# Scaling and scattering an expert's output by halves, and another order for the last group's routing

## What was changed

VectorE scales the second half of y as soon as its product is complete and then the first half; each half has its own semaphore and its own scatter. TensorE computes the whole second half before the first (before: in turns, chunk by chunk). GpSimd keeps the column of each put in a register instead of moving indices through two buffers, so two of three small copies for each item go; `sb("room_ahead_of_items", [P, 16])` keeps the tiles behind at their places or near them. In the last group, TensorE issues the logits at chunk 2 instead of 3, the ranks at 6 instead of 7, and the list matmuls at 3 instead of 4; VectorE computes the combine weights ahead of the plan and the lists, and takes item 2 (its weights and its low part) behind them. GpSimd waits for the plan alone and reads it ahead of its wait for the lists.

```diff
@@ -175,9 +175,8 @@
         w1_lo = [sb(f"w1_lo{i}", [P, DC, F], F32R) for i in range(2)]
         w2_lo = [sb(f"w2_lo{i}", [P, FC, D], F32R) for i in range(2)]
         get_idx = sb("get_idx", [P, 2], I32)
-        put_new = sb("put_new", [P, 2], I32)
-        put_next = sb("put_next", [P, 2], I32)
         put_idx = sb("put_idx", [P, 2], I32)
+        sb("room_ahead_of_items", [P, 16])
         rows0 = sb("rows0", [P, ROW])
         rows1 = sb("rows1", [P, ROW])
         rows = [rows0, rows1]
@@ -275,6 +274,7 @@
         run_s = sem("totals_done")
         cnt_ps = sem("counts_in_psum")
         gets_listed = sem("rows_to_gather_listed")
+        plan_s = sem("plan_ready")
         lists = sem("lists_ready")
         w1_in = [sem("ffn_w1_0_loaded"), sem("ffn_w1_1_loaded")]
         w2_in = [sem("ffn_w2_0_loaded"), sem("ffn_w2_1_loaded")]
@@ -293,12 +293,14 @@
         xt_hi = sem("item_high_part_done")
         h_hi = sem("hidden_high_parts_done")
         h_sb = sem("hidden_pairs_split")
+        y1_ps = sem("second_half_of_y_in_psum")
         y_ps = sem("y_in_psum")
         b2w_s = sem("weighted_bias_done")
+        y1_s = sem("second_half_of_y_scaled")
         y_s = sem("y_scaled")
         cw_moved = sem("cw_moved")
-        put_s = sem("rows_added")
-        put_q = sem("put_queue_moved")
+        put_s = [sem("first_half_rows_added"), sem("second_half_rows_added")]
+        put_q = sem("put_indices_copied")
 
         block = stack.enter_context(nc.Block())
 
@@ -397,7 +399,8 @@
                 n = sp.value_load(items[0:1, e:e + 1], min_val=2, max_val=N // ITEM)
                 sp.reg_add(done, done, n)
             total = sp.snap(done)
-            wait_alone(sp, put_s, (total + 1) * 32)
+            for half in range(2):
+                wait_alone(sp, put_s[half], (total + 1) * 16)
 
 
         @block.tensor
@@ -645,17 +648,18 @@
                         m = pe.matmul(hidden, w_hi[:, c, :], xT_lo[:, c, :], start=False, stop=(c == DC - 1))
                     m.then_inc(h_ps, 1)
 
-            def second_product(par, halves, hp):
-
+            def second_product(par, half, hp):
+
+                y = ps[:, PT + half, 0:D]
                 for f in range(FC):
                     if f % 2 == 0:
                         pe.wait_ge(h_sb, hp + f // 2 + 3)
-                    for half in halves:
-                        y = ps[:, PT + half, 0:D]
-                        h_hi_f, h_lo_f = (h[:, f, half * P:(half + 1) * P] for h in (hT_hi, hT_lo))
-                        pe.matmul(y, h_lo_f, w2_hi[par][:, f, :], start=(f == 0), stop=False)
-                        pe.matmul(y, h_hi_f, w2_lo[par][:, f, :], start=False, stop=False)
-                        m = pe.matmul(y, h_hi_f, w2_hi[par][:, f, :], start=False, stop=(f == FC - 1))
+                    h_hi_f, h_lo_f = (h[:, f, half * P:(half + 1) * P] for h in (hT_hi, hT_lo))
+                    m = pe.matmul(y, h_lo_f, w2_hi[par][:, f, :], start=(f == 0), stop=False)
+                    if f == 0 and half == 0:
+                        m.then_inc(y1_ps, 1)
+                    pe.matmul(y, h_hi_f, w2_lo[par][:, f, :], start=False, stop=False)
+                    m = pe.matmul(y, h_hi_f, w2_hi[par][:, f, :], start=False, stop=(f == FC - 1))
                 return m
 
             def first_item():
@@ -667,11 +671,11 @@
                     if f == 1:
                         pe.wait_ge(o_read, NB)
                         turn_x2(NB - 1, PT)
-                    if f == 3:
+                    if f == 2:
                         pe.wait_ge(lg_read, NB - 1)
                         pe.wait_ge(xn2T_sb, NB)
                         logits(NB - 1, U - 1)
-                    if f == 7:
+                    if f == 6:
                         rank_group(NU - 1)
                     if f >= 4:
                         pe.wait_ge(first_h_act, f - 3)
@@ -682,13 +686,14 @@
                 turn_item(2)
                 counts()
                 for f in range(FC):
-                    if f == 4:
+                    if f == 3:
                         place_ids(NU)
                     pe.wait_ge(first_h_act, f + 1)
-                    for half in range(2):
+                    for half, signal in ((1, y1_ps), (0, y_ps)):
                         m = pe.matmul(ps[:, PT + half, 0:D], h_raw[:, f, half * P:(half + 1) * P], w2_raw[0][:, f, :],
                                       start=(f == 0), stop=(f == FC - 1))
-                m.then_inc(y_ps, 1)
+                        if f == FC - 1:
+                            m.then_inc(signal, 1)
 
             def item(phase, par, may_be_half=True):
 
@@ -700,10 +705,10 @@
                 pe.wait_ge(y_s, k + 1)
                 if may_be_half:
                     with pe.If_ne(second_half, 0):
-                        second_product(par, [1], hp)
-                    second_product(par, [0], hp).then_inc(y_ps, 1)
+                        second_product(par, 1, hp)
                 else:
-                    second_product(par, [0, 1], hp).then_inc(y_ps, 1)
+                    second_product(par, 1, hp)
+                second_product(par, 0, hp).then_inc(y_ps, 1)
                 pe.reg_add(g, g, 1)
                 pe.reg_add(chunks, chunks, FC)
                 pe.reg_add(pairs, pairs, FC // 2)
@@ -1243,7 +1248,9 @@
             dve.memset(cw[:], 0.0).then_inc(cw_out, 16)
 
             dve.memset(cw_next[:], 0.0).then_inc(xt_sb, 2)
-            dve.memset(cw_now[:], 0.0).then_inc(y_s, 2)
+            did(dve.memset(cw_now[:], 0.0))
+            dve.memset(yw[1][:], 0.0).then_inc(y1_s, 2)
+            dve.memset(yw[0][:], 0.0).then_inc(y_s, 2)
             dve.memset(h_chunk[:, 0, 0:1], 0.0).then_inc(h_sb, 2)
             settle()
             for par in range(2):
@@ -1313,6 +1320,10 @@
             for k in range(TOPK):
                 one_hots(last, k)
             settle()
+            route_terms(last)
+            sum_tops()
+            route_inverse()
+            route_weights(last)
 
 
             did(dve.tensor_scalar(tiles_of[:], cnt_i[:, 0], P.bit_length() - 1, None, ALU.arith_shift_right))
@@ -1325,14 +1336,8 @@
             did(dve.tensor_tensor(left_items[:], items[:], taken[:], ALU.subtract))
             did(dve.tensor_tensor(pe_plan[:], more_items[:], taken[:], ALU.subtract))
             settle()
-            did(dve.scalar_tensor_tensor(pe_plan[:], pe_plan[:], 2.0, last_full[:], ALU.mult, ALU.add))
-
-            take_weights(2)
-            split_item(2)
-            route_terms(last)
-            sum_tops()
-            route_inverse()
-            route_weights(last)
+            dve.scalar_tensor_tensor(pe_plan[:], pe_plan[:], 2.0, last_full[:], ALU.mult, ALU.add).then_inc(plan_s, 1)
+
             route_add(NU)
             dve.wait_ge(ids_s, NU + 1)
 
@@ -1341,15 +1346,20 @@
             dve.wait_ge(gets_listed, 1)
             settle()
             dve.scalar_tensor_tensor(ids_put[:], ids[:], -1.0, ids_f[:], ALU.add, ALU.add).then_inc(lists, 1)
-
-
-            dve.wait_ge(y_ps, 1)
+            take_weights(2)
+            split_item(2)
+
+
+            def scale_half(half, k, weight):
+
+                dve.wait_ge((y_ps, y1_ps)[half], k)
+                dve.wait_ge(put_s[half], k * 16)
+                dve.scalar_tensor_tensor(yw[half][:], ps[:, PT + half, 0:D], weight, b2w[:, half, :],
+                                         ALU.mult, ALU.add).then_inc((y_s, y1_s)[half], 1)
+
             dve.wait_ge(b2w_s, 1)
-            dve.wait_ge(put_s, 32)
-            for half in range(2):
-                m = dve.scalar_tensor_tensor(yw[half][:], ps[:, PT + half, 0:D], cw_early[:, half, 0:1], b2w[:, half, :],
-                                             ALU.mult, ALU.add)
-            m.then_inc(y_s, 1)
+            for half in (1, 0):
+                scale_half(half, 1, cw_early[:, half, 0:1])
 
             g = dve.alloc_register("dve_item")
             dve.reg_mov(g, 2)
@@ -1374,16 +1384,13 @@
                 take_weights(k + 1)
                 split_item(k + 1)
                 if next_par is not None:
-                    for j in range(3):
+                    for j in range(2):
                         low_quarter(e, next_par, j)
-                dve.wait_ge(y_ps, k)
                 dve.wait_ge(b2w_s, k)
-                dve.wait_ge(put_s, k * 32)
-                for half in range(2):
-                    m = dve.scalar_tensor_tensor(yw[half][:], ps[:, PT + half, 0:D],
-                                                 cw_now[:, half, bass.ds(e, 1)], b2w[:, half, :],
-                                                 ALU.mult, ALU.add)
-                m.then_inc(y_s, 1)
+                scale_half(1, k, cw_now[:, 1, bass.ds(e, 1)])
+                if next_par is not None:
+                    low_quarter(e, next_par, 2)
+                scale_half(0, k, cw_now[:, 0, bass.ds(e, 1)])
                 if next_par is not None:
                     low_quarter(e, next_par, 3)
```

(62 more changed lines are left out.)

## What the kernel has to compute

```python
x = x + xattn(layernorm(x), ctx, ctx)          # 16 batches, one core
# feed-forward on the normalised x:
gate_scores = softmax(x @ Wg + bg)
topk_scores, topk_idx = top_k(gate_scores, 2)
topk_scores = topk_scores / (sum(topk_scores) + 1e-08)
combine_w = einsum('bsk,bske->bse', topk_scores, one_hot(topk_idx, 8))
for e in range(8):
    h = gelu(x @ W1[e] + b1[e])                # 256 -> 1024
    y = h @ W2[e] + b2[e]                      # 1024 -> 256
    output = output + y * combine_w[..., e:e + 1]
```

## The kernel as it stood

| | before |
|---|---|
| median of 3 runs | 429.43 us |
| profiled execution, its own time | 428.25 us |
| span of its profile | 426.5 us |
| TensorE busy | 390.5 us (92%) |
| VectorE busy | 295.6 us (69%) |
| ScalarE busy | 236.1 us (55%) |
| GpSimd busy | 182.4 us (43%) |
| scatters (`out<-yw,put_idx`) | 44, 1.70 us each on GpSimd |
| gathers in the loop (`rows<-token_table,get_idx`) | 40, 1.04 us each on GpSimd |

### One profiled run, no edit

One profiled execution on the slowest core, in us unless ns is written; L12 is line 12 of the kernel. 1 busy time (PEld: TensorE's weight loads), 2 busy tenths in 40 slices (PEclk: granted clock), 3 DMA queues, 4 the chain that ended last, 5 costly groups with the idle time before them and its releaser, 6 DMA issues.

```text
span 426.5 us, 12706 instructions
## 1 busy us (share of the span) xinstructions
PE 390.5 (92%) x4348; PEld 362.3 (85%) x4349; DVE 295.6 (69%) x825; ACT 236.1 (55%) x500; POOL 182.4 (43%) x246
## 2 busy tenths in 40 slices
PE   3899999989999977997799999999999999999990
PEld 3688888878878855887799999999999999999990
DVE  5568787887877883685657846969595856865550
ACT  3487756656655444545346635757374745744440
POOL 4154111111111115027557656756656564764553
PEclk9999999999999996899999999999999999999996
DMA  8981111111111012247932731546445232131330
GB/s 211 377 294 41 38 39 53 51 40 49 37 37 29 26 29 88 72 140 217 276 54 39 224 65 35 175 102 197 87 130 143 38 50 39 35 50 29 50 50 4
DMA packets 33030, 39.90 MB, mean 94 GB/s; under 512 B 6684, under 2 KB 29160, under 8 KB 32872
## 3 DMA queue, kind: packets, MB, share of 16 engines
q1 hardware_dynamic: 23904, 29.04, 21.1%
q0 software_dynamic: 8448, 10.16, 13.5%
q10 hardware_dynamic: 648, 0.31, 0.3%
HBM read 31.03 MB, written 10.03 MB: 96 GB/s over the span
## 4 chain that ended last, share of the span: by engine, by line
PE 59%; DVE 14%; issue 11%; DMA 7%; POOL 3%; ACT 2%; POOLq 1%; DVEq 1%; ACTq 0%
PE ps L640 7%; PE ps L641 7%; PE ps L645 7%; PE ps L656 6%; PE ps L658 6%; PE ps L657 6%; DVE negmax L964 4%; DMA out<-yw,put_idx 3%; PE ps L679 2%; PE ps L451 2%; DMA rows<-token_table,get_idx 2%; PE ps L484 2%; PE ps L625 2%; PE ps L457 2%; PE ps L475 2%
## 5 line engine op out<-in xcount | busy, mean ns | idle before, releaser
L874 ACT ACTIVATE h_chunk<-ps,bias_now 128x256 f32<-128x256 f32 x160 | 75.6, 476 | 98.9 <-PE ps L645 81.2
L1498 POOL DMA_INDIRECT out<-yw,put_idx x44 | 74.6, 1695 | 24.2 <-issue 14.0
L640 PE MATMUL ps<-xT_hi,w_hi 128*128 128x256 f32 x320 | 82.8, 281 | 1.7 <-issue 1.7
L641 PE MATMUL ps<-xT_hi,w_lo 128*128 128x256 f32 x320 | 82.0, 279 | 0.0
L656 PE MATMUL ps<-w_hi,hT_lo 128*128 128x256 f32 x280 | 80.4, 287 | 0.2
L657 PE MATMUL ps<-w_lo,hT_hi 128*128 128x256 f32 x280 | 78.1, 279 | 0.0
L658 PE MATMUL ps<-w_hi,hT_hi 128*128 128x256 f32 x280 | 78.0, 279 | 0.0
L645 PE MATMUL ps<-xT_lo,w_hi 128*128 128x256 f32 x320 | 63.3, 279 | 0.0
L640 PEld LDWEIGHTS ps<-xT_hi,w_hi 128*128 128x128 f32 x320 | 60.0, 188 | 2.5 <-issue 2.3
L641 PEld LDWEIGHTS ps<-xT_hi,w_lo 128*128 128x128 f32 x320 | 60.1, 188 | 0.0
L1371 DVE TENSOR_TENSOR hT_lo<-h_chunk,hT_hi 128x512 fp32r<-128x512 f32 x80 | 55.7, 696 | 2.8
(11 more groups left out here) (195 smaller groups left out, 692.0 us busy)
## 6 DMA issues: line engine op xcount, KB each, us to landing
w_raw<-in_L_ffn_W SPq DMA_DIRECT2D x18, 1024.0 KB, 6.5
ctxT<-in_ctx SPq DMA_DIRECT2D x16, 128.0 KB, 2.2
out<-x SPq DMA_DIRECT2D x16, 128.0 KB, 1.7
token_table<-xn SPq DMA_DIRECT2D x16, 128.0 KB, 1.7
x_all<-in_x SPq DMA_DIRECT2D x1, 1536.0 KB, 9.9
b_bc<-in_L_ffn_b SPq DMA_DIRECT2D x1, 1024.0 KB, 14.6
out<-yw,put_idx POOLq DMA_INDIRECT x44, 3.9
rows<-token_table,get_idx POOLq DMA_INDIRECT x40
```

The costliest lines, as they stand in the source:

```text
L640: pe.matmul(hidden, w_hi[:, c, :], xT_hi[:, c, :], start=(c == 0), stop=False)
L641: pe.matmul(hidden, w_lo[:, c, :], xT_hi[:, c, :], start=False, stop=False)
L874: act.activation(h_chunk[:, f % 4, :], ps[:, HB[f % 4], 0:ITEM], ACT.Gelu_apprx_tanh, bias=bias_now[par][:, f:f + 1]).then_inc(h_act, 1)
L1498: pool.indirect_dma_start(out_rows, bass.IndirectOffsetOnAxis(put_idx[:, half:half + 1], 0), yw[half][:], None, bounds_check=N - 1, oob_is ...
```

## A guess before measuring

TensorE was taken to run almost without a gap from 213 us, leaving only its few waits and the tail to win. The terms 2.0 + 1.3 + 1.3 + 0.2 = 4.8 us gave 424.6 us, range 422.3 to 427.6.

## On the chip

Run time went down by 0.92%.

The changed kernel takes 424.4 us (median of 15 runs, 421.44 to 426.77), the kernel before, run beside it, 428.55 us (15 runs, 425.16 to 430.72). The ratio is 0.9908, 95% interval 0.9879 to 0.9937. The profiled execution took 424.4 us, with a span of 422.7 us in place of 426.5 us.

A forecast was written before the change was run, and what follows sets the result against it.

The forecast's parts named there:

- First gather: TensorE's wait for the third item's rows: index copy near 187 us, some 2 us sooner; 2.0 us won.
- The stall of about 0.8 us before the list matmuls: TensorE asks for the list matmuls one chunk sooner, but their one-hots still come at about 182.0 us: about 0.8 us stalled.
- Second gather: TensorE's 2.09 us wait for the next gather: two copies fewer and earlier scatters remove most of it, 1.3 us.
- Tail: After the last matmul: second half's scatter issued first, about 416.6 us, first half's about 418.6 us; 1.3 us earlier.
- The strongest way to the other side: Product by halves: where VectorE runs late, TensorE ends up to 2.1 us later per expert; 432 us; chance of slower 0.04.
- small waits: Small TensorE waits later in the kernel, perhaps 0.2 us won.

## Looking back

### Why the prediction was right, and where two of its terms were mis-sized

The forecast was 424.6 us, between 422.3 and 427.6 us; 424.4 us was measured, against 428.55 us before (ratio 0.9908, interval 0.9879 to 0.9937). Direction and range held, and so did the chain of causes given for the largest term, the first gather. That the two numbers agree within 0.2 us is luck: the forecast started from 429.43 us, a median of three runs that is 0.9 us above the later one, and took off 4.8 us, where 3.6 us is won between runs with the same TensorE clock (4.15 us between the medians).

**The main cause is the new order of the last group's routing** (TensorE's logits, ranks and list matmuls a chunk sooner, VectorE's combine weights ahead of the plan and item 2 behind the lists, GpSimd's plan ahead of its wait for the lists). It alone, put on the kernel before, makes it 426.51 us, ratio 0.9930 [0.9893, 0.9967], and 2.2 to 2.6 us faster where runs with the same TensorE clock are compared. Taking only that order out of the changed kernel costs 1.7 to 1.9 us. With it TensorE's wait for the third item's rows falls from 2.92 us to 0.72 us, and without it it is 2.97 us again.

**First gather: forecast 2.0 us, measured 0.9 us.** The forecast was that GpSimd copies the third item's indices some 2 us sooner, near 187 us, and that its rows come as much sooner. The copy came at 186.56 us, released by the split of item 2 as named; counted from the first item's first product it is 1.9 us sooner (2.4 us by the times in the two traces). The stall of about 0.8 us before the list matmuls was named in the forecast too, and is 0.80 us. What was mis-sized is the landing. Before, GpSimd issued the gather's second half here:

```profile
191.72 1.04 POOL L1488 DMA_INDIRECT rows<-token_table,get_idx  x1 [0.30 <-issue]
```

It took 2.79 us from there to TensorE's transposes at 194.51 us. After, it is issued at 188.79 us, 2.4 us sooner by the same count, and takes 4.35 us, because its new place is right behind the load of W2 for expert 2, issued at 186.80 us; the DMA engines are 97% busy from 188 to 192 us. With this load held back until the rows had landed, they took at most 3.05 us and TensorE didn't wait. So 2.44 us sooner and 1.56 us slower make 0.88 us.

Without the collision no more than the 0.72 us of TensorE's remaining wait would come on top, 1.6 us in all, because TensorE itself comes to the transposes 1.3 us later, counted from the first item's first product, and not 0.8 us: 0.80 us is the stall, 0.3 us is lost ahead of it, where TensorE's clock comes back 0.5 us later after the first product than before (granted clock 0.50 until 172.8 us in both traces), and 0.2 us is a pace of 0.71 us and not 0.68 us for each chunk, which the kernel before shows too once only its index copies are changed, so that it isn't a cost of the new order. The Trainium skill, "DMA: Bandwidth & Descriptors", section "Queues, rings and completion order", says that each DMA engine takes turns between the queues that have work. By that rule a small gather beside a 1 MB load is slowed and not stopped, and the trace agrees: 4.35 us in place of 2.79 us.

**Second gather: forecast 1.3 us, measured 1.45 us.** The distance between the third and fourth item's transposes fell from 14.05 to 12.60 us. The reason given was two copies fewer and earlier scatters. Either one is enough: with the copies kept and only the routing order new, the distance is 12.54 us; with the kernel before and only the two copies for each item taken out, 12.58 us. What holds the gather is its index copy on GpSimd, which takes 0.18 us elsewhere. Here it runs beside VectorE's subtractions for the low part of a weight (`w_lo`, 1.22 us each). Of before, VectorE and GpSimd:

```profile
196.77 2.36 DVE L1028 TENSOR_TENSOR w_lo<-w_raw,w_hi 128x1024 fp32r<-128x1024 f32 x2 [0.25 <-ACT w_hi L784]
196.83 2.61 POOL L1498 DMA_INDIRECT out<-yw,put_idx  x1 [0.30 <-DVE xT_lo L1295]
198.87 1.85 POOL L1548 COPY get_idx<-ids_get 128x2 int32 x1
199.47 1.23 DVE L1028 TENSOR_TENSOR w_lo<-w_raw,w_hi 128x1024 fp32r<-128x1024 f32 x1 [0.34 <-ACT w_hi L784]
```

Of the changed kernel, VectorE; GpSimd's copy is at the same time, from 195.40 us to 196.67 us:

```profile
195.40 2.36 DVE L1033 TENSOR_TENSOR w_lo<-w_raw,w_hi 128x1024 fp32r<-128x1024 f32 x2 [0.25 <-ACT w_hi L789]
```

The copy ends within 0.05 us of the end of one of these subtractions: of the third one before (200.72 us), where it came last behind the second scatter, and of the first one (about 196.6 us) in the changed kernel and in both kernels with a single edit. With the routing order taken out of the changed kernel it is the second. The gather is then issued 7.06, 4.38 and 5.50 us after the third item's transposes. So each of the two edits, put on the kernel before, lets the copy end with the first subtraction, the earliest that any of these traces shows, and they don't add. That the subtractions hold the copy is read from these equal ends; no run moved them alone. Here too the transfer gave part of the gain back: the gather's second half is issued 2.57 us sooner and takes 6.76 us and not 5.64 us to the transposes. In the changed kernel the two index copies, put back for each item, cost nothing that can be measured (423.92 us, 5 runs). Scaling and scattering by halves is not needed for this gain: neither of the two kernels with a single edit has it.

**Tail: forecast 1.3 us, measured 0.76 us.** This number was the shift of the last scatter's issue. It did come out sooner: 2.58 us after the last matmul and not 4.01 us, a shift of 1.4 us. But the last item has an empty second half. Before, the real rows went first (2.13 us after the last matmul) and the last scatter had only skipped rows; now the empty half goes ahead, the real rows wait behind it on GpSimd and are the last to land. The DMA engines' GB/s in 40 equal slices show it, of the kernel before from 416 to 426.5 us and of the changed kernel from 412 to 422.7 us:

```profile
GB/s 0 0 0 0 0 0 0 0 0 0 0 0 0 0 0 4 53 55 36 12 0 0 0 4 0 0 0 0 0 0 0 0 0 0 0 0 0 0 0 0
GB/s 0 0 0 0 0 0 0 0 0 0 0 0 2 2 0 0 0 0 0 31 44 39 23 19 0 0 0 0 0 0 0 0 0 0 0 0 0 0 0 0
```

The real rows moved until 421.3 us, 5.3 us after the last matmul, and the skipped ones' few bytes near 422.2 us; now the real rows move until 418.4 us, 5.9 us after it, and nothing follows. In both the span ends 4.2 to 4.3 us after the last of it. Measured from the last matmul to the end of the span, the four traces with halves take 9.96 us on the mean and the four without 10.73 us: the last issue is 1.53 us sooner, and from it to the end it takes 0.76 us longer. The forecast's error was to count an issue as the end. The Trainium skill, "Perfetto Trace Analysis", section "DMA Instruction — SWDGE (GPSIMD)", says that the profile's end of such an instruction is the end of making descriptors and not of moving data; the trace agrees, with 1.55 us on GpSimd for the last scatter and, over all scatters, a median of 3.9 us from issue to landing.

**The strongest way to the other side didn't come.** The fear was that a product by halves would make TensorE wait for VectorE's split after its wait for a scatter, up to 2.1 us once per expert, to 432 us. In the changed kernel's trace no such wait of TensorE exists, and the changed kernel with only the halves undone is no faster (422.66 against 422.36 us, 426.55 against 425.58 us). VectorE's waits for a scatter fell from 8.0 us in two to 5.5 us in three, the longest from 4.7 to 2.7 us. The wait does exist in two variants: 0.16 us once with the routing order undone, and 0.53 and 0.24 us where the load of W2 was moved, so that three loads came in one row.

So the sum of 4.8 us became 0.9 + 1.45 + 0.76 = 3.1 us from the terms named, where 3.6 us is measured between runs of the same clock. Some 0.5 us is left over, for which the forecast had 0.2 us of small waits. The index copy of the first gather and the last scatter came sooner by what the forecast said or a little more; that their transfers would take as long as before was taken for granted, and there the two terms went wrong.

**Open.** The stretch from the fourth item's transposes to the last matmul is 0.56 us shorter than before in the changed kernel's trace (206.80 us), but it differs by more from trace to trace (206.77 to 209.05 us in six variants), and no run says what is in it. The new routing order is itself several edits: TensorE's logits, ranks and list matmuls a chunk sooner, VectorE's weights ahead of the plan, item 2 behind the lists, GpSimd's plan read ahead of its wait. No run takes them apart. The halves gave 0.76 us in the tail, with four traces on each side that don't overlap (9.80 to 10.16 us and 10.58 to 10.78 us); in the kernel's time, where undoing them costs 0.3 to 1.0 us between runs of the same clock, this is not shown beyond the scatter.

### What to carry to other kernels

A wait that ends in a transfer can be worth less than the shift of its issue: here three issues came 2.4, 2.6 and 1.5 us sooner, and 0.9, 1.45 and 0.76 us were left of it. Look at what else the transfer meets at its new time, and whether the waiting engine itself arrives later. Ask of the last transfers which one carries data; with an empty one ahead, the real one was issued 1.88 us behind it. And when two edits free the same engine ahead of the same event, try each alone: undoing one of them from the finished kernel hides what both do.

### What the runs showed of the hardware

The same program has two kinds of executions here, about 3.3 us apart, and TensorE's mean granted clock tells them apart (up to 0.983, and 0.987 or more). Windows of the kernel before and of the changed kernel with its put indices moved through two buffers again, 163 to 166 us and 166 to 169 us (length, busy times of TensorE, weight loads, VectorE, ScalarE and GpSimd, granted clock, DMA share, GB/s). Of before:

```profile
163.00:166.00 3.00, 2.54 (x12) 2.14 (x11) 1.95 (x7) 0.37 (x1) 0.15 (x1) 0.50 0.38 116
166.00:169.00 3.00, 2.32 (x7) 1.48 (x6) 0.41 (x1) 2.07 (x3) 1.74 (x4) 0.50 0.17 56
```

Of the other:

```profile
163.00:166.00 3.00, 1.64 (x12) 1.37 (x13) 1.64 (x6) 0.80 (x2) 0.78 (x1) 1.00 0.35 107
166.00:169.00 3.00, 2.33 (x14) 1.82 (x13) 0.81 (x4) 2.49 (x5) 1.77 (x4) 1.00 0.27 90
```

In both TensorE had waited 1.64 us for the exponentials and 0.80 us for the output that it then transposes, just ahead; in one the clock fell to 1.2 GHz (0.50) near 163 us and came back by about 173 us, in the other it stayed at 2.4 GHz. The first four matmuls of the first item then take 2.08 us in the one and 1.13 us in the other. By the mean clock, 6 of the changed kernel's 15 runs were without this stretch, and 10 of the 38 of before, so part of the difference between two medians can be the mix: here the medians differ by 4.15 us and runs of one kind by 3.6 to 3.7 us. What decides the kind was not tried. The Trainium skill, "TensorE: Matmul & The Clock Gate", section "Part 1: The HAM clock gate (the "warmup" mystery)", says that this clock has only two levels; the rows agree, with 0.50 and 1.00 in every stretch away from a change.
